# Comparisons by pointer in the gated pass, half of its destination one-hots on ScalarE, node steps moved

### What does this kernel compute?

```python
h = jnp.maximum(_layernorm(x), 0.0)
theta = h[dst] - h[src]
w = sigmoid(relu(theta @ W1 + b1) @ W2 + b2)              # per edge
agg = segment_sum(w * theta, dst)
x = x + agg + indeg * (h @ W4 + b4)
h = jnp.maximum(_layernorm(x), 0.0)
# two convolutions: D^-1/2 (S + I) D^-1/2 h W, with S the weighted adjacency matrix,
# layer norm behind each, relu between them
x = x + conv2(relu(norm(conv1(h))))
```

### What was edited?

Four columns of each group's destination one-hots (those of the second half) are made by ScalarE, as relu(1 - (rel - i)^2), in place of VectorE's comparison; the tile of destinations gets a third buffer, and a semaphore says when the first (odd count) and second step are done. The build steps inside the gated pass compare four columns with four instructions, each with a pointer to one scalar per partition, in place of one tensor-tensor instruction with broadcast operands; the later build steps keep that one. The load of a tile's sums is issued two groups earlier, and three of the node steps (the product, the turn and the last scaling) stand one or two places later in the order of TensorE and VectorE.

```diff
@@ -276,7 +276,7 @@
         tst = [sb(f"tst{b}", [P, TB, F]) for b in range(2)]
 
         idx = [sb(f"idx{b}", [P, K], I32) for b in range(2)]
-        relp = [sb(f"relp{b}", [P, K]) for b in range(2)]
+        relp = [sb(f"relp{b}", [P, K]) for b in range(3)]
         degs = sb("degs", [P, 2 * DT])
         runs = sb("runs", [P, DT + 1])
         pair_deg = sb("pair_deg", [P, 1])
@@ -434,6 +434,7 @@
         nodes += [dict(zip((shared + turned).split(), conv[0].values())),
                   node_sems("c", shared + turned),
                   dict(zip(shared.split(), conv[2].values()))]
+        far_made = sem("far_made")
         hot_made, starts_made, starts_mm = sem("hot_made"), sem("starts_made"), sem("starts_mm")
         stat, sd, norm, rs = sem("stat"), sem("sd"), sem("norm"), sem("rs")
         h_stored = [sem("h_stored0"), sem("h_stored1")]
@@ -583,7 +584,7 @@
                 s, b = passes[0], g % 2
                 part = slice(g * GE, (g + 1) * GE)
                 sp.dma_start(relr[b][:, :], relr_d[part].partition_broadcast(P)).then_inc(s["rel_ready"][b], 16)
-                sp.dma_start(relp[b][:, :], relp_d[part].rearrange("(p j) -> p j", j=K)).then_inc(s["rel_ready"][b], 16)
+                sp.dma_start(relp[g % 3][:, :], relp_d[part].rearrange("(p j) -> p j", j=K)).then_inc(s["rel_ready"][b], 16)
                 sp.dma_start(eww[b][:, :], ew[part].rearrange("(p j) -> p j", j=K)).then_inc(s["rel_ready"][b], 16)
 
             def load_pwin(g):
@@ -607,6 +608,8 @@
                         sp.wait_ge(s["rows_ready"][u], 16 * KU * (g // 2))
                     load_idx(g)
                     sp.wait_ge(s["oh_ready"][b], g // 2)
+                    if g > 2:
+                        sp.wait_ge(far_made, 2 * (g - 3) + 2)
                 load_rel(g)
                 if g > 1:
                     sp.wait_ge(s["psE_ready"][1], g - 1)
@@ -713,8 +716,8 @@
                         saved += 1
                     if g % 2:
                         store_windows(g // 2)
-                    if g % 4 == 0 and LAG <= g // 4 < QUADS:
-                        sums_of(g // 4 - LAG)
+                    if g % 4 == 2 and LAG <= g // 4 + 1 < QUADS:
+                        sums_of(g // 4 + 1 - LAG)
                     if g % 4 == 3 and LAG < g // 4:
                         table_rows(1, g // 4 - LAG - 1, g // 4 - LAG - 1)
                     if g >= 2 and (g - 2, 1) in STEP_AT and saved % PIECES == 0 \
@@ -1011,6 +1014,19 @@
                                           scale=V[b][:, jj, C_W:C_W + 1])
                 done.then_inc(s["rows_used"][u], 1)
 
+            def late_one_hots(g):
+
+                s, b = passes[0], g % 2
+                act.wait_ge(s["rel_ready"][b], 48 * (g // 2 + 1))
+                if g > 1:
+                    act.wait_ge(s["acc_done"][b], g // 2)
+                for j in range(KU, K):
+                    done = act.activation(oh[b][:, j, :], iota_row[:, :], ACT.Square, bias=relp[g % 3][:, j:j + 1], scale=-1.0)
+                done.then_inc(far_made, 1)
+                act.wait_ge(far_made, 2 * g + 1)
+                act.activation(oh[b][:, KU:K, :], oh[b][:, KU:K, :], ACT.Relu, bias=V[b][:, 0, C_ONE:C_ONE + 1], scale=-1.0)\
+                   .then_inc(far_made, 1)
+
             def store_window(g):
 
                 s, b = passes[0], g % 2
@@ -1111,6 +1127,7 @@
                 gate_rows(0, 0)
                 gate_rows(0, 1)
                 node_rows(0)
+                late_one_hots(0)
                 for g in range(NG):
                     for h in range(U):
                         if g + 1 < NG:
@@ -1119,6 +1136,8 @@
                             build_act(at)
                         if h == 0:
                             store_window(g)
+                            if g + 1 < NG:
+                                late_one_hots(g + 1)
                         if (g, h) == (G0 - 1, 0):
                             fields_out(0)
                         t = g // 4 - LAG
@@ -1228,6 +1247,8 @@
                     pe.wait_ge(s["oh_ready"][b], g // 2 + 1)
                     if g > 1:
                         pe.wait_ge(s["R_ready"][b], g // 2 + b)
+                else:
+                    pe.wait_ge(far_made, 2 * g + 2)
                 pe.wait_ge(s["rows_used"][U * b + h], g // 2 + 1)
                 for j in range(KU):
                     jj = h * KU + j
@@ -1337,9 +1358,9 @@
 
             def node_pe(t, u):
 
-                if u == 0 and t:
+                if u == 2 and t:
                     product_rows(0, t - 1)
-                if u == 6 and t < EARLY:
+                if u == 7 and t < EARLY:
                     turn_rows(0, t)
 
             def pe_dense():
@@ -1643,8 +1664,8 @@
                     dve.wait_ge(s["acc_done"][b], g // 2)
                 dve.tensor_scalar(shift[b][:, :], iota_dif[:, :], delta[:, g:g + 1], None, ALU.is_equal)
                 dve.tensor_copy(V[b][:, :, C_EW:C_EW + 1], eww[b][:, :].unsqueeze(2))
-                for j in range(K):
-                    done = dve.tensor_scalar(oh[b][:, j, :], iota_row[:, :], relp[b][:, j:j + 1], None, ALU.is_equal)
+                for j in range(KU):
+                    done = dve.tensor_scalar(oh[b][:, j, :], iota_row[:, :], relp[g % 3][:, j:j + 1], None, ALU.is_equal)
                 done.then_inc(s["oh_ready"][b], 1)
 
             def gate_sums(g, h):
@@ -1759,7 +1780,7 @@
 
             def node_dve(t, u):
 
-                if u == 5 and t:
+                if u == 7 and t:
                     node_step(t - 1, 9)
                 if u in NODE_AT and t < EARLY:
                     node_step(t, NODE_AT[u])
@@ -1776,10 +1797,13 @@
                 if at >= S1 + RING:
                     dve.wait_ge(sel_used, at - RING + 1)
                 first = (t % 2) * HALF + st * PPS
-                dve.tensor_tensor(sel_a, iota_row[:, :].unsqueeze(1).broadcast_to([P, PPS, P]),
-                                  f[:, 0, first:first + PPS].unsqueeze(2).broadcast_to([P, PPS, P]), ALU.is_equal)
+                if at >= S0:
+                    dve.tensor_tensor(sel_a, iota_row[:, :].unsqueeze(1).broadcast_to([P, PPS, P]),
+                                      f[:, 0, first:first + PPS].unsqueeze(2).broadcast_to([P, PPS, P]), ALU.is_equal)
                 for q in range(PPS):
                     e = first + q
+                    if at < S0:
+                        dve.tensor_scalar(sel_a[:, q, :], iota_row[:, :], f[:, 0, e:e + 1], None, ALU.is_equal)
                     done = dve.tensor_scalar(sel_k[:, q, :], iota_row[:, 0:KEYS], f[:, 1, e:e + 1], f[:, 2, e:e + 1],
                                              ALU.is_equal, ALU.mult)
                 done.then_inc(sel_made, 1)
```

### What does the profiler show before the change?

How to read it: one execution, slowest core, us unless ns; L and a number is a source line. 1 busy time by engine, 2 the same in 40 slices (tenths; PEclk the granted TensorE clock), 3 DMA queues, 4 the chain that set the end, 5 groups by cost and what they waited for, 6 DMA issues and landing times. The chain is left out here.

```text
span 3584.0 us, 78091 instructions
## 1 busy us (share of the span) xinstructions
PE 2951.9 (82%) x26341; PEld 2884.8 (80%) x26341; DVE 2451.6 (68%) x11219; ACT 1197.1 (33%) x3417; POOL 2479.0 (69%) x2461
## 2 busy tenths in 40 slices
PE   3566778787888777877787788779899999999999
PEld 3466677787777777777787777778899999999998
DVE  4444578888888888888888888879844443444443
ACT  3233445454455444544454445432200000000000
POOL 1577777777777777777777777716467674677775
PEclk7788899999999999999999999969999999999999
DMA  5556556676666666666676666634477877777776
GB/s 152 163 158 159 162 154 204 200 210 193 202 206 208 195 203 201 210 193 197 201 207 195 203 204 211 194 116 156 181 287 287 301 284 286 275 300 281 294 294 224
DMA packets 418825, 766.11 MB, mean 214 GB/s; under 512 B 158241, under 2 KB 296561, under 8 KB 408935
## 3 DMA queue, kind: packets, MB, share of 16 engines
q1 hardware_dynamic: 283052, 479.04, 38.5%
q0 software_dynamic: 104128, 267.61, 26.1%
q10 hardware_dynamic: 31248, 14.48, 1.4%
HBM read 602.46 MB, written 178.24 MB: 218 GB/s over the span
## 5 line engine op out<-in xcount | busy, mean ns | idle before, releaser
L851 POOL DMA_INDIRECT rows<-table,idx x1616 | 1666.9, 1031 | 530.9 <-issue 479.5
L874 POOL DMA_INDIRECT V<-table,relr x792 | 766.8, 968 | 399.0 <-issue 224.8
L1234 PE MATMUL psA<-V,oh 128*128 128x131 f32 x3232 | 494.3, 300 | 109.3 <-ACT V L1010 108.5
L1221 PE MATMUL psE<-rows,neg 128*128 128x128 f32 x3232 | 471.3, 291 | 126.5 <-DMA rows<-table,idx 126.2
L1234 PEld LDWEIGHTS psA<-V,oh 128*128 128x128 f32 x3232 | 449.3, 212 | 131.0 <-issue 84.6
L1221 PEld LDWEIGHTS psE<-rows,neg 128*128 128x128 f32 x3232 | 409.2, 199 | 140.9 <-DMA rows<-table,idx 140.2
L1010 ACT ACTIVATE V<-rows,V 128x128 f32<-128x128 f32 x1616 | 516.8, 390 | 13.1
L1657 DVE SCALAR_TENSOR_TENSOR psE<-psE,v_w 128x128 f32<-128x128 f32 x1616 | 418.4, 318 | 88.9 <-PE psE L1221 88.4
L1005 ACT ACTIVATE V<-z,b2col 128x4 f32<-128x4 f32 x404 | 121.7, 301 | 1035.3 <-DVE psE L1657 1020.2
L1217 PE MATMUL psE<-pwin,ohT 128*128 128x128 bf16 x4848 | 342.2, 221 | 16.7 <-DMA pwin<-pwin_d 16.7
L1647 DVE TENSOR_SCALAR oh<-iota_row,relp 128x128 f32<-128x128 f32 x1616 | 341.8, 297 | 0.0
(11 more groups left out here) (200 smaller groups left out, 5189.4 us busy)
## 6 DMA issues: line engine op xcount, KB each, us to landing
A<-s_d SPq DMA_DIRECT2D x36, 3136.0 KB
H<-s_d SPq DMA_DIRECT2D x35, 3136.0 KB
relr<-relr_d SPq DMA_DIRECT2D x202, 256.0 KB
s_d<-A SPq DMA_DIRECT2D x57, 768.0 KB
s_d<-H SPq DMA_DIRECT2D x57, 768.0 KB
rows<-table,idx POOLq DMA_INDIRECT x1616
pwin<-pwin_d SPq DMA_DIRECT2D x202, 96.0 KB
s_d<-A SPq DMA_DIRECT2D x19, 832.0 KB
```

The lines of the kernel that those rows point to most:

```text
L851: pool.indirect_dma_start(out=rows[u][:, j, :], out_offset=None, in_=tables[0], in_offset=bass.IndirectOffsetOnAxis(ap=idx[b][:, h * KU + ...
L874: pool.indirect_dma_start(out=g_slot[u][:, j, :], out_offset=None, in_=tables[n], in_offset=bass.IndirectOffsetOnAxis(ap=e_src[tile_no % 2 ...
L1221: done = pe.matmul(psE[h][:, j, :], neg[:, :], rows[u][:, j, 0:F], start=False, stop=(j == KU - 1))
L1234: pe.matmul(psA[b][:, 0:AW], oh[b][:, jj, :], V[b][:, jj, 0:AW], start=(jj == 0), stop=False)
```

### How long did it take before?

| | |
|---|---|
| time, median of 3 | 3586.42 us (3581.2 to 3591.72) |
| the profiled execution | 3585.93 us, span 3584.0 us |
| granted TensorE clock, mean | 0.924 |
| TensorE busy | 2951.9 us (82%) |
| GpSimd busy | 2479.0 us (69%) |
| VectorE busy | 2451.6 us (68%) |
| ScalarE busy | 1197.1 us (33%) |

### What was predicted before the run?

The prediction took GpSimd's gathers to bound the gated pass: a group falls from about 11.2 to 10.45 us, and some 170 groups times 0.75 us save 125 us, giving 3462 us, in 3415 to 3530.

### Did it help?

| | before | changed |
|---|---|---|
| median of the timed runs | 3588.38 us (3581.2 to 3591.72, 4 runs) | 3442.9 us (3438.97 to 3449.3, 4 runs) |
| span of the profiled execution | 3584.0 us | 3438.6 us |
| granted TensorE clock, mean | 0.924 | 0.953 |

What follows compares the result with a forecast made beforehand.

Steps and rivals of the forecast that it cites:

- Two engines fill the pass: Gated pass: GpSimd's gathers and gaps take 10.8 of 11.2 us a group; VectorE loses 1.5 us waiting for sums.
- So GpSimd decides: Gated pass: VectorE falls to some 9.5 us a group, so GpSimd's gathers, at about 0.98 us, set 10.2 us.
- The prediction's rival: Gathers in the gated pass: long ones have another cause, 10.8 us remains the floor, only some 65 us go; no separate chance.
- The term for waiting: GpSimd in the gated pass: some waiting raises a group from 10.2 to 10.45 us.
- The step that missed: VectorE's build work: four one-hots handed to ScalarE remove 0.82 us a group, helping bring VectorE to some 9.5 us.
- The wait for the sums: VectorE's node steps: 6.0 us lost in four groups, 1.5 us a group; most should go with the earlier load.
- The way to the other side: ScalarE's new work precedes second-half gating, GpSimd waits for rows; 0.3 us longer a group gives about 3640 us; slower: 0.04.

### Why the prediction came out, and which of its terms did not

The main cause: the load of each tile's sums is issued two groups earlier, and GpSimd's gathers are no longer held up by the four-column tensor-tensor comparison, in whose place the pointer comparisons stand. (A group is 1024 edges; four groups end a tile of 128 nodes, whose finished sums are loaded for a chain of node steps. Three of these steps, a product and a turn of rows on TensorE and a scaling on VectorE, were moved too.) The kernel before with these two edits alone took 3441 us, the time of the whole change (3443 us, from 3588). Neither is enough by itself: with the earlier load alone the kernel took 3532 us, and with the pointer comparisons alone 3631 us, slower than before.

- **Two engines fill the pass.** The prediction said that two engines fill the 11.2 us of a group, GpSimd with 10.8 us and VectorE, which loses 1.5 us of them to a wait for the sums. That held, and it is why the parts don't add up. With the pointer comparisons alone the gathers fell from 1.047 to 0.966 us, but VectorE had more to do and still waited for the sums, and the group grew from 11.18 to 11.44 us, GpSimd waiting for rows to come free. With the load alone VectorE's wait for the sums went, and the group stopped at 10.87 us, with GpSimd back to back.

- **"So GpSimd decides", at 0.98 us a gather.** Right for the changed kernel: gathers of 0.968 us and 0.30 us between two of them make 8 x 1.268 = 10.1 us, and the gathers for the dense matrix, five in 58 groups, add 0.12; 10.29 us were measured. GpSimd waited for nothing else for more than 0.3 us at a time. With the tensor-tensor comparison put back into the changed kernel the gathers took 1.014 us and the kernel 3514 us, although VectorE had less to do. The prediction's rival, that the long gathers have another cause and only some 65 us go, fell with that: 55 us is what the earlier load gives where the comparison stays and the gathers take 1.040 us.

- **The term for waiting was too large.** The prediction allowed GpSimd a quarter of a microsecond of waiting a group (10.2 to 10.45 us), with no row behind that size. With the load out of the way there was next to none; 170 groups times 0.16 us (10.45 less 10.29) are 27 us, of which 4 us were given back behind the pass: about the 20 us between the forecast (125 us saved) and the 145 us measured.

- **The step that missed: the one-hots on ScalarE.** The prediction counted 0.82 us a group for them to bring VectorE to 9.5 us, under GpSimd. VectorE did fall (458 of 500 us busy, 495 without this part), but with all one-hots on VectorE the changed kernel took 3446 us, and 3441 us without the moved steps as well. A VectorE that is 99% busy was fast enough; this part of the change brought nothing. Some of what VectorE saved came back as waiting: in the changed kernel it stood 0.28 us a group (16.2 of 600 us) for ScalarE's standard deviation, and not at all in the kernel before or with all one-hots on VectorE.

- **The wait for the sums was read too small.** The prediction took 1.5 us a group off VectorE for it and counted nothing else. The late load stopped ScalarE and TensorE too: with the load and the three moved steps put back into the changed kernel, TensorE stood 5.6 us a tile for rows that ScalarE copies, and with the load early 0.75 us. Nor was VectorE's wait a constant of the load. It was 4.4 us a tile where VectorE had most to do (10.1 us a group, with the pointer comparisons alone) and 6.0 us in the kernel before (9.5 us a group), which fits a reader that comes earlier and waits longer. But at 9.4 us a group it was 6.0 us with only the load put back and 6.8 with the three steps put back as well, so work alone does not set it. Putting only the load back took 3637 us and putting the load and the three steps back 3699 us, where a sum of busy times and the old wait gave 3530. The three steps by themselves are worth about 11 us with the load early (3454 us with them at their old places) and 61 us with it late.

- **The way to the other side** was that ScalarE's one-hots stand ahead of its gating and rows come free later. A loss shows only where the load is late: there the kernel with one-hots on ScalarE (3699 us) was 67 us slower than the one without (3631 us, pointer comparisons alone), with GpSimd's wait for ScalarE at 79.6 for 59.8 us in 600. VectorE had 0.7 us a group less to do there and waited 1.1 us more: 0.6 for the sums, 0.3 for ScalarE's standard deviation, the rest for TensorE. Which of these waits leads to the others was not shown. With the load early GpSimd waited 4.9 us in 600 for ScalarE, and the path is closed. The one-hots alone in the kernel before were not tried.

- **The clock.** The granted TensorE clock in the middle of the pass (1500 to 2000 us, a mean over stretches at 2.4 and at 1.2 GHz, 1.00 being 2.4) went from 0.92 to 0.98, while TensorE's busy time went from 393 to 420 us of the 500. It goes with the pace in all runs here (0.91 to 0.93 where the load is late, 0.94 to 0.95 with it early and the stretched gathers, 0.96 to 0.99 with both); what it gave by itself was not measured.

### What carries over to other kernels?

Where two engines are each taken up for 97% of a pass, waits included, take the idle time of each apart: an edit that shortens one alone can lose time on the other, and here only the pair paid in full. Look first for a load that is issued at about the moment at which its reader arrives: here every engine that stood behind the reader in order waited too, and taking work off the reader did not help while the load was late (3699 us for 3631). And of two forms of an operation, the slower one can be the better: four pointer comparisons cost VectorE 0.2 us more than one tensor-tensor instruction and gave GpSimd 0.08 us a gather.

### What did the runs show of the hardware?

A gather on GpSimd is held up by the four-column comparison with two tensor inputs (0.68 us) only if the comparison is already running. Worked out from the starts and ends of 313 gathers of the kernel before, 1200 to 1640 us:

| four-column tensor-tensor comparison | gathers | mean of a gather |
|---|---|---|
| running, about 0.6 us left | 22 | 1.41 us |
| running, about 0.5 us left | 6 | 1.33 us |
| running, about 0.4 us left | 27 | 1.25 us |
| running, about 0.3 us left | 4 | 1.10 us |
| running, about 0.2 us left | 8 | 1.01 us |
| running, less than 0.15 us left | 6 | 0.94 us |
| starts while the gather runs | 51 | 0.95 us |

The gather takes 0.95 us and what is left of the comparison, less some 0.15 us. The Trainium skill says in "SBUF — State Buffer", section "SBUF: two separate sides", that VectorE and GpSimd share a port pair as an exclusive lock, which a VectorE operation with two SBUF inputs takes against a GpSimd operation that reads SBUF, and that whichever starts first keeps it while the other is blocked. The table agrees as far as the gather is the one that is blocked. The other way round the trace does not agree: the 51 comparisons that started while a gather ran took 0.687 us, and the 65 others of that stretch 0.682 us, so none was held up by a gather that had started first.

Two other forms follow the same law, and one does not. In the changed kernel, 1200 to 1800 us, an operation on 1024 bf16 elements with one tensor input (0.47 us, `ohT`) stretched the gathers that began with about 0.3 us of it left to 1.09 us on average (11 of them), and with about 0.2 us left to 1.00 us (5). The pointer comparisons of 128 elements, one each 0.2 us, do it too: gathers that began with about 0.2 us of one left took 0.99 us (8 of them), as beside the tensor-tensor comparison. They are over so soon that it hardly matters: all 102 gathers that began in one took 0.951 us on average, at most 1.01. The operation that reduces TensorE's sums, which reads and writes PSUM and takes one input from SBUF (0.32 us), does not do it: all 76 gathers that began in one took 0.946 us, among them 37 that began with about 0.2 us of it left.
